# Experts computed for chosen tokens only, from rows sorted by expert in DRAM

### Which function is being tuned?

```python
# heads: for each token, scores among its 16 heads of 16 values
scores = jnp.einsum('bshd,bstd->bsht', q, k) / jnp.sqrt(jnp.float32(HD))
weights = jax.nn.softmax(scores, axis=-1)
attn = jnp.einsum('bsht,bstd->bshd', weights, v)
...
# experts: N = 2048 tokens, E = 64, I = 64, H = 256, TOP_K = 8
logits = x @ gate_w.T
topv, topi = jax.lax.top_k(logits, TOP_K)
rw = jax.nn.softmax(topv.astype(jnp.float32), axis=-1).astype(x.dtype)
W = jnp.zeros((N, E), x.dtype).at[jnp.arange(N)[:, None], topi].set(rw)
gu = jnp.einsum('nh,eih->nei', x, gu_w)
gate, up = (gu[..., :I], gu[..., I:])
inter = jax.nn.silu(gate) * up
inter_w = inter * W[:, :, None]
out = jnp.einsum('nei,ehi->nh', inter_w, dp_w)
sh_inter = jax.nn.silu(x @ sh_gate_w.T) * (x @ sh_up_w.T)
sh_out = sh_inter @ sh_down_w.T
sh_g = jax.nn.sigmoid(x @ sh_gate1_w.T)
out = out + sh_g * sh_out
```

### Which lines change?

The expert loop over all tokens goes. Tokens are handled in two halves of 1024 (eight tiles). For each tile, matmuls with a triangular matrix give each token its rank among the tokens of each chosen expert, and GpSimd writes the tile's rows eight times to a DRAM buffer with 1024 rows reserved per expert (eight indirect DMAs of 128 rows of 1 KB). Each half has its own buffer of 64 x 1024 + 128 rows of 1 KB, which SyncE first fills with zeros. A table gives 128 blocks of 128 rows per half their starting row and expert. A step takes two blocks: SyncE reads four table entries into registers and issues four loads (two of 128 KB of rows, two of 256 KB of weights), TensorE turns the rows and multiplies in f32, without the split, and ScalarE copies the result out and stores 256 KB to a second DRAM buffer. Each half has 64 such steps and four for the shared expert. Then GpSimd gathers eight rows for every token, and VectorE forms the weighted sum. The first half is combined while the second half's blocks run. In the heads, the sum over the 16 value products moves from additions on VectorE and GpSimd to 32 accumulating matmuls with the identity; the probabilities are normalized before it. All tiles now start eight slots apart, and the expert steps begin only when eight tiles are routed.

```diff
+CHUNKS = 2
+ROWS = 1024
+BLOCKS = 128
+PAIRS = BLOCKS // 2
+SHARED = 16 // CHUNKS // 2
+ZERO = 256
+CLEARS = 9
+PLAN = {
+    "project": 0, "v_out": 1, "rotate": 1, "rope": 2, "score_dve": 3, "score0": 3, "score1": 4, "sum0": 5, "sum1": 6,
+    "lower": 7, "exp": 8, "normalize": 9, "value_dve": 9, "value0": 9, "value1": 10, "gather_values": 13, "a_high": 14,
+    "a_low": 15, "output": 16, "residual": 17, "power": 18, "scale": 19, "turn_x": 20, "x_high": 21, "x_low": 22,
+    "logits": 23, "logits_out": 24, "best": 25, "rank": 26, "place": 27, "scatter": 28, "extract": 28,
+    "weigh0": 29, "weigh1": 30, "weigh2": 31,
 }
...
+LAST = 31
+SPACING = 8
+TABLE_AT = PLAN["place"] + 1
+TABLE_LEN = 3
...
+    def _gather_values(self, pe, t):
+        pe.wait_ge(self.pv_dve, t + 1)
+        pe.wait_ge(self.pv_pool, 2 * (t + 1))
         self.wait_bank(pe, "aT", t)
         for kc in range(2):
-            mm = pe.transpose(self.bank("aT", t)[:, P * kc:P * kc + P],
-                              self.a[:, t % 2, 8 * kc:8 * kc + 8, :].rearrange("p h n -> p (h n)"), self.ident[:])
+            for g in range(HEADS):
+                mm = pe.matmul(self.bank("aT")[:, P * kc:P * kc + P],
+                               self.pv[:, g, 8 * kc:8 * kc + 8, :].rearrange("p h n -> p (h n)"), self.ident[:],
+                               start=g == 0, stop=g == HEADS - 1)
         mm.then_inc(self.aT_ready, 1)
...
+    def _rank(self, pe, t):
+        pe.wait_ge(self.masked, t + 1)
+        if t % self.per:
+            pe.wait_ge(self.placed, t)
+        self.wait_bank(pe, "rank", t)
+        pe.matmul(self.bank("rank")[:, 0:EXPERTS], self.tri[:], self.mask[:, t % 2, :], start=True, stop=False)
+        pe.matmul(self.bank("rank")[:, 0:EXPERTS], self.ones[:], self.counts(t), start=False, stop=True).then_inc(self.rank_ready, 1)
...
+            if "scatter" in steps:
+                pool.wait_ge(self.idx_ready, t + 1)
+                pool.wait_ge(self.x_new, t + 1)
+                ch = t // self.per
+                if t % self.per == 0:
+                    pool.wait_ge(self.cleared_rows[ch], 16 * CLEARS)
+                for kk in range(TOP):
+                    pool.indirect_dma_start(self.xs[ch][:], bass.IndirectOffsetOnAxis(self.idx[:, t, kk:kk + 1], 0),
+                                            self.X[:, t, :], None).then_inc(self.scattered[ch], 16)
...
+    def _place(self, dve, t):
+        nc, link = self.nc, self.link
+        dve.wait_ge(self.rank_ready, t + 1)
+        nc.vector.tensor_tensor(self.key[:, t, :], self.bank("rank")[:, 0:EXPERTS], self.mask[:, t % 2, :], ALU.mult).then_inc(self.keyed, 1)
+        if t == self.per:
+            dve.wait_ge(self.tab_ready, 1)
+        nc.vector.tensor_tensor(self.msum[:, (t + 1) % 2, :], self.counts(t), self.mask[:, t % 2, :], ALU.add).then_inc(self.placed, 1)
+        dve.wait_ge(self.keyed, t + 1)
+        link(nc.vector.max(self.pos[:, t, :], self.key[:, t, :]))
+        nc.vector.tensor_scalar(self.idx[:, t, :], self.pos[:, t, :], -1.0, None, ALU.add).then_inc(self.idx_ready, 1)
+        dve.wait_ge(self.placed, t + 1)
...
+class Experts:
+    RING = 4
+    STEPS = PAIRS + SHARED
...
+    def sp(self, sp, n):
+        r = n % self.RING
+        ch, p = divmod(n, self.STEPS)
+        if n >= self.RING:
+            sp.wait_ge(self.y_ready, n - self.RING + 1)
+        if p == 0:
+            sp.wait_ge(self.heads.tab_ready, ch + 1)
+            sp.wait_ge(self.heads.scattered[ch], 16 * TOP * self.heads.per)
+        if self.shared(n):
+            for blk in range(2):
+                sp.dma_start(self.w[:, r, blk, :], self.d["experts"][EXPERTS]).then_inc(self.fetched[r], 16)
+            return
+        places = []
+        for blk in range(2):
+            b = 2 * p + blk
+            row = sp.value_load(self.heads.off[0:1, ch, b:b + 1], min_val=0, max_val=EXPERTS * ROWS)
+            e = sp.value_load(self.heads.exp[0:1, ch, b:b + 1], min_val=0, max_val=EXPERTS - 1)
+            places.append((row, e))
+        for blk, (row, e) in enumerate(places):
+            sp.dma_start(self.xb[:, r, blk, :], self.xs[ch][bass.ds(row, P), :]).then_inc(self.fetched[r], 16)
+            sp.dma_start(self.w[:, r, blk, :], self.d["experts"][bass.ds(e, 1)].rearrange("a p n -> (a p) n")).then_inc(self.fetched[r], 16)
...
+    def pe(self, pe, n):
+        if n < self.N:
+            r = n % self.RING
+            if n >= 1:
+                pe.wait_ge(self.xT_out, n)
+            pe.wait_ge(self.fetched[r], self.fetched_by(n))
+            for blk in range(2):
+                for kc in range(2):
+                    x = self.X[:, self.tile(n, blk), P * kc:P * kc + P] if self.shared(n) else self.xb[:, r, blk, P * kc:P * kc + P]
+                    mm = pe.transpose(self.p_x[:, P * (2 * blk + kc):P * (2 * blk + kc) + P], x, self.ident[:])
+            mm.then_inc(self.turned, 1)
+        m = n - 1
+        if 0 <= m < self.N:
+            r = m % self.RING
+            pe.wait_ge(self.xT_out, m + 1)
+            if m >= 2:
+                pe.wait_ge(self.inter_ready, m - 1)
+            for blk in range(2):
+                for kc in range(2):
+                    mm = pe.matmul(self.p_gu[m % 2][:, P * blk:P * blk + P],
+                                   self.w[:, r, blk, P * kc:P * kc + P], self.xT[:, m % 2, P * (2 * blk + kc):P * (2 * blk + kc) + P],
+                                   start=kc == 0, stop=kc == 1)
+            mm.then_inc(self.gu_ready, 1)
+        m = n - 2
+        if 0 <= m < self.N:
+            r = m % self.RING
+            pe.wait_ge(self.inter_ready, m + 1)
+            if m >= 2:
+                routed, shared = self.routed_before(m - 1)
+                if self.shared(m - 2):
+                    pe.wait_ge(self.shared_out, 2 * shared)
+                else:
+                    pe.wait_ge(self.y_out, routed)
+            if m == 0:
+                pe.wait_ge(self.cleared, 1)
+            for blk in range(2):
+                mm = pe.matmul(self.p_y[m % 2][:, 256 * blk:256 * blk + 256], self.inter[:, m % 2, P * blk:P * blk + P],
+                               self.w[:, r, blk, 256:512], start=True, stop=True)
+            mm.then_inc(self.y_ready, 1)
...
+    def act(self, act, n):
+        nc = self.nc
+        if n < self.N:
+            act.wait_ge(self.turned, n + 1)
+            if n >= 2:
+                act.wait_ge(self.gu_ready, n - 1)
+            nc.scalar.copy(self.xT[:, n % 2, :], self.p_x[:]).then_inc(self.xT_out, 1)
+        m = n - 1
+        if 0 <= m < self.N:
+            act.wait_ge(self.gu_ready, m + 1)
+            if m >= 2:
+                act.wait_ge(self.inter_ready, m - 1)
+            nc.scalar.activation(self.gated[64:128, m % 2, :], self.p_gu[m % 2][0:64, 0:256], ACT.Silu).then_inc(self.gated_ready, 1)
+        m = n - 2
+        if 0 <= m < self.N and not self.shared(m):
+            ch, p = divmod(m, self.STEPS)
+            i = self.routed_before(m)[0]
+            act.wait_ge(self.y_ready, m + 1)
+            if i >= 3:
+                act.wait_ge(self.ystored[i % 3], 16 * (i // 3))
+            nc.scalar.copy(self.yev[:, i % 3, :], self.p_y[m % 2][:]).then_inc(self.y_out, 1)
+            act.wait_ge(self.y_out, i + 1)
+            act.dma_start(self.ys[ch][256 * p:256 * p + 256, :].rearrange("(b s) n -> s b n", s=P),
+                          self.yev[:, i % 3, :].rearrange("p (b n) -> p b n", b=2)).then_inc(self.ystored[i % 3], 16)
...
+    def dve(self, dve, n):
+        nc = self.nc
+        m = n - 1
+        if 0 <= m < self.N:
+            if m == 0:
+                nc.vector.memset(self.inter[64:128], 0.0).then_inc(self.cleared, 1)
+            dve.wait_ge(self.gated_ready, m + 1)
+            if m >= 2:
+                dve.wait_ge(self.y_ready, m - 1)
+            nc.vector.tensor_tensor(self.inter[0:64, m % 2, :], self.gated[64:128, m % 2, :],
+                                    self.p_gu[m % 2][64:128, 0:256], ALU.mult).then_inc(self.inter_ready, 1)
...
+    def gather(self, pool, u):
+        ch = u // self.heads.per
+        if u % self.heads.per == 0:
+            last = (ch + 1) * PAIRS
+            for i in range(3):
+                pool.wait_ge(self.ystored[i], 16 * len(range(i, last, 3)))
+            pool.wait_ge(self.heads.idx2_ready, self.heads.per // 8 * (ch + 1))
+        if u >= 2:
+            pool.wait_ge(self.combined, u - 1)
+        for kk in range(TOP):
+            pool.indirect_dma_start(self.G[:, u % 2, kk, :], None, self.ys[ch][:],
+                                    bass.IndirectOffsetOnAxis(self.heads.idx2[:, u, kk:kk + 1], 0)).then_inc(self.collected[u % 2], 16)
+    def combine(self, dve, u, link):
+        nc, h = self.nc, self.heads
+        ch = u // h.per
+        dve.wait_ge(self.shared_out, 2 * SHARED * (ch + 1))
+        dve.wait_ge(self.collected[u % 2], 16 * TOP * (u // 2 + 1))
+        if u >= 4:
+            dve.wait_ge(self.stored[u % 4], 16 * (u // 4))
```

(178 more changed lines are left out.)

692 lines of the change are left out of this document (259 added, 433 removed).

### What did one profiled run look like?

The page is one execution under the profiler, slowest core; times in us unless marked ns, Lnnn a source line. Parts: engine busy times, 40 slices in busy tenths (PEclk is TensorE's granted clock), DMA queues, the critical chain, the costliest instruction groups (busy, mean ns, idle before and its releaser), DMA issues.

```text
span 1226.3 us, 13999 instructions
## 1 busy us (share of the span) xinstructions
PE 1003.2 (82%) x4268; PEld 767.7 (63%) x4268; DVE 910.7 (74%) x1265; ACT 460.2 (38%) x968; POOL 634.3 (52%) x506
## 2 busy tenths in 40 slices
PE   5999999985633258988979778897879999999996
PEld 4888877753322146766757557675667777767774
DVE  5555444699999988898897988889786556555555
ACT  4323334232110024534535343453534445444442
POOL 0011125476476556786865876686665444443442
PEclk8999999999855569999989898998999999999998
DMA  5200000000000012222212121221223223333230
GB/s 169 64 1 1 1 12 34 2 0 1 0 1 0 1 32 73 91 64 72 91 60 63 67 87 60 74 90 60 73 72 99 90 91 95 101 104 95 91 92 31
DMA packets 28361, 70.65 MB, mean 58 GB/s; under 512 B 4480, under 2 KB 9856, under 8 KB 28288
## 3 DMA queue, kind: packets, MB, share of 16 engines
q1 hardware_dynamic: 28288, 69.76, 18.2%
HBM read 67.65 MB, written 2.10 MB: 57 GB/s over the span
## 4 chain that ended last, share of the span: by engine, by line
PE 37%; DVE 32%; issue 11%; ACT 9%; POOL 6%; ACTq 0%; DVEq 0%; POOLq 0%
PE bank L1435 13%; DVE sb_il L1343 9%; PE bank L1410 9%; PE attention_o L402 4%; ACT sb_ih L1268 3%; PE attention_s L375 3%; DVE sb_pv L1075 3%; ACT sb_guh L1240 3%; DVE sb_pv L1072 2%; DVE sb_X L318 2%; DVE sb_pv L1076 2%; DVE sb_score L1044 2%; PE bank L533 1%; ACT sb_sel L1239 1%; POOL sb_prod L965 1%
## 5 line engine op out<-in xcount | busy, mean ns | idle before, releaser
L1343 DVE TENSOR_TENSOR sb_il<-sb_inter,sb_ih 128x512 fp32r<-128x512 f32 x132 | 172.9, 1310 | 147.9 <-ACT sb_ih L1268 147.3
L1287 POOL TENSOR_TENSOR sb_dl<-sb_w_experts,sb_dh 128x256 fp32r<-128x256 f32 x132 | 111.7, 846 | 285.4 <-ACT sb_dh L1232 284.2
L1410 PE MATMUL bank<-sb_XH,sb_guh 128*128 128x512 f32 x528 | 218.7, 414 | 16.1 <-POOL sb_gul L1295 11.6
L1410 PE MATMUL bank<-sb_XH,sb_gul 128*128 128x512 f32 x528 | 213.5, 404 | 0.0
L1410 PE MATMUL bank<-sb_XL,sb_guh 128*128 128x512 f32 x528 | 213.4, 404 | 0.0
L1232 ACT CAST sb_dh<-sb_w_experts 128x256 fp32r<-128x256 f32 x132 | 53.6, 406 | 339.8 <-PE bank L1435 339.8
L1295 POOL TENSOR_TENSOR sb_gul<-sb_w_experts,sb_guh 128x512 fp32r<-128x512 f32 x132 | 178.0, 1348 | 0.0
L1435 PE MATMUL bank<-sb_ih,sb_dh 128*128 128x512 f32 x264 | 112.7, 427 | 36.9 <-DVE sb_il L1343 36.7
L965 POOL TENSOR_TENSOR sb_prod<-sb_rope 128x1024 f32<-128x1024 f32 x48 | 126.8, 2653 | 18.5 <-DVE sb_rope L1032 16.6
L1410 PEld LDWEIGHTS bank<-sb_XH,sb_guh 128*128 128x128 f32 x528 | 102.9, 195 | 45.0 <-POOL sb_gul L1295 14.0
L1410 PEld LDWEIGHTS bank<-sb_XH,sb_gul 128*128 128x128 f32 x528 | 103.0, 195 | 24.1
(11 more groups left out here) (209 smaller groups left out, 2025.8 us busy)
## 6 DMA issues: line engine op xcount, KB each, us to landing
sb_w_experts<-in_experts SPq DMA_DIRECT2D x132, 448.0 KB, 3.2
sb_xf<-in_xT SPq DMA_DIRECT2D x4, 512.0 KB, 7.1
sb_X<-in_x SPq DMA_DIRECT2D x1, 2048.0 KB, 13.6
out<-sb_y_experts SPq DMA_DIRECT2D x8, 256.0 KB, 2.2
sb_l_wf<-in_l_wqkv SPq DMA_DIRECT2D x1, 768.0 KB, 4.7
sb_wf<-in_wqkv SPq DMA_DIRECT2D x1, 512.0 KB, 5.7
sb_wf<-in_wqkv SPq DMA_DIRECT2D x1, 256.0 KB, 2.8
sb_l_wof<-in_l_wo SPq DMA_DIRECT2D x1, 256.0 KB, 4.6
```

What stands on the lines that cost most here:

```text
L1287: nc.gpsimd.tensor_tensor(dl[:, n % 2], w[:, n % RING, 512:768], dh[:, n % 2].bitcast(F32), ALU.subtract).then_inc(dl_ready, 1)
L1343: nc.vector.tensor_tensor(il[:, i, :], inter[:, i, :], ih[:, i, :].bitcast(F32), ALU.subtract).then_inc(il_ready, 1)
L1410: mm = pe.matmul(dst[:], wt[:, i, 256 * kc + o:256 * kc + o + P], x[:, kc, s], start=m == 0, stop=m == 5)
```

### What were the times without the change?

| | |
|---|---|
| time, median of 3 (lowest to highest) | 1225.43 us (1223.52 to 1232.45) |
| the profiled execution: span | 1226.3 us |
| TensorE (PE) busy | 1003.2 us, 82% of the span |
| VectorE (DVE) busy | 910.7 us, 74% |
| GpSimd (POOL) busy | 634.3 us, 52% |
| ScalarE (ACT) busy | 460.2 us, 38% |
| moved by DMA | 70.65 MB, mean 58 GB/s |
| chain that ended last | PE 37%, DVE 32%, issue 11%, ACT 9%, POOL 6% |

### What was expected?

The old expert loop was taken as bound by TensorE; in its place, a later start of 540 us, 136 steps paced by matmuls plus fetch at 620 us and a 90 us tail sum to 1250 us, range 1110 to 1420 us.

### What happened to the run time?

Run time went up by 23.2%.

The changed kernel takes 1511.4 us (four runs, 1510.4 to 1512.44) against 1224.47 us for the kernel before: a ratio of 1.2324, 95% interval 1.2271 to 1.2377. It is 287 us slower. The profiled execution has a span of 1508.9 us.

What follows compares the result with a forecast made beforehand.

Steps and rivals of the forecast that it cites:

- the start: Before the first expert step: eight routed tiles, about ten tiles' work (515 us), and SyncE's zeros (481 to 590 us); taken as 540 us.
- 136 expert steps: The new expert loop after the start: 4.2 to 5 us a step, 620 us for 136 steps.
- a tail: After the steps: the second half's gathers, eight tiles at some 11 us each, 90 us.
- the fetch loop of the expert steps: In the expert steps: two steps cost one step's matmuls plus one fetch, 4.2 to 5 us a step.
- The fetch: In the steps' loop: register reads, issues and 768 KB landing, estimated at 6 to 7 us.
- TensorE's part: One expert step's TensorE work: about 2.3 us, by the f32 matmul of 379 ns for 256 columns.
- The strongest way to the other side: Reads and issues cost little, fetch lands in 5 us, step 3.8 us; start at 515 us, end near 1112 us.

### Why was the prediction right or wrong?

The forecast was 1250 us, range 1110 to 1420 us, slower rather than faster. The direction was right, but hardly forecast: slower had been given 0.50, faster 0.42. The time, 1511.4 us, lies outside the range. The sum had three terms: the start, 136 expert steps, and a tail.

**Main cause: the fetch loop of the expert steps.** A step's buffers are freed by its last product, two steps behind its first use, so with four buffers a fetch and one step's matmuls follow each other, and two steps share that loop. The prediction named this loop and put it at 4.2 to 5 us a step, 620 us for 136 steps. It measured 6.1 us and 829 us. This term is off by 209 us of the 259 by which the profiled span missed the forecast. The mechanism was right; both parts of the loop were too small. (As they stand, they add up to 4.2 to 4.7 us a step, not 5.)

The fetch was put at 6 to 7 us. One turn of the loop, from a last product to the last product two steps on, shows 8.1: about 2.5 us for SyncE's four register reads, 2.2 us for its issues, 3.4 us until the weights landed. On the mean of the second half's routed steps it was 8.4 us, and another 0.8 until SyncE was free.

TensorE's part was put at 2.3 us, from an f32 matmul of 379 ns at full clock. It was 3.9 us in that turn and 3.5 us on the mean of the second half. At a granted clock of 1.00 (2.4 GHz) it was 2.4 us, close to the forecast; at 0.50 (1.2 GHz) the same work took 4.5 us. From 1010 to 1220 us TensorE, busy 117 of 210 us and idle between steps, was granted 0.76 on the mean: its four transposes took 1.08 us at 0.50 after 3.0 us of idleness, 0.63 us at 1.00 after 1.4 us. On this the Trainium skill says ("TensorE: Matmul & The Clock Gate", section "What's actually happening"): "the default state is throttled, and activity releases the throttle"; the trace agrees.

Shown by runs: a fifth buffer alone brought 1511 us to 1348 us with the same transfers and matmuls; constant addresses instead of the register reads alone brought it to 1352 us; both together to 1242 us (two runs, 1234 and 1251). That is 269 of the 287 us by which the change is slower. Loading only a quarter of the columns brought it to no less than 1418 us, so the volume of the transfers was not what set the pace. What the lower clock costs was not tested by a run of its own.

**The strongest way to the other side** was that register reads and issues cost little and a fetch lands in 5 us. They cost 4.7 us by themselves in that turn, before anything landed. The reads stand one by one on the queue that also issues the loads, and the forecast had no row for them. For this price the Trainium skill gives about 600 ns as the floor of a `tensor_load` ("DMA: Bandwidth & Descriptors", section "Latency and other measured facts"); the trace does not bear that out as a floor, since a read took 269 ns in the median. From one read to the next, with the register instructions behind it, it was 0.55 us.

**The start** was put at 540 us, from VectorE's work on ten tiles and from the zeros that fill the row buffers. It came at 586 us, and for another reason. The zeros went at 342 GB/s and were not in the way: they had ended by about 465 us, and SyncE, which had issued them all, waited 142.1 us for the first half's row writes. VectorE was busy only 174 of 250 us from 340 to 590 us. GpSimd set the pace: per tile, eight row writes, the first of 3.1 us and seven of about 0.96 us, 12.0 us with the gaps, stood between the two score products, and VectorE's softmax needed the second. A tile took 32.3 us. Moved behind that product, a tile took 27.3 us, the first step came 36 us earlier, and the kernel took 1486 us, 25 us less (17 by the spans of the profiled executions, since the steps behind it took 19 us longer). The prediction had no row for GpSimd's writes and left them out of this term. Waiting for eight routed tiles instead of four remains: even so the first step came 100 us later than the expert loop of the kernel before.

**The tail** was put at 90 us, about 11 us for each of the last eight tiles. It measured 94 us, on the chain for each tile as eight gathers of about 0.95 us and their gaps.

**What the change saves** shows only when the loop is loosened: with a fifth buffer and constant addresses a step took 4.2 us, 3.5 us in the second half, where the 16 DMA engines were 0.96 busy. With the row writes moved besides, the kernel took 1204.7 us, 0.98 of the kernel before (0.972 to 0.989).

**What stays open.** In the runs without register reads the blocks are read in order, not by the routing; whether the true order would land as fast was not tried. So no run shows a kernel that follows the routing and is no slower than the kernel before. The value sums on TensorE were not measured alone.

### What carries over to other kernels?

Count how many steps lie between the instruction that frees a buffer and the one that needs the next load in it: of four buffers here, two were in use by the pipeline's depth, and the whole latency of a fetch, reads and issues included, had to fit into the rest. Price everything on the queue that issues loads, since reads of addresses on it are serial with them. Here a fetch was twice as long as a step's own matmuls (8.1 us to 3.9): another buffer gave 163 us, leaving out the reads 160; reading the addresses ahead was not tried. A forecast that takes matmuls at full clock should ask what TensorE is granted when it waits between steps. When the work shrinks and no engine is full afterwards, follow one turn of the chain before changing the volume.

### What did the runs show of the hardware that had not been expected?

- A small VectorE instruction can last as long as the GpSimd instruction beside it. In the changed kernel, the conversion of eight numbers a partition to row indices took 171 ns at best and 2482 ns in the median. The timelines of VectorE and GpSimd show it side by side:

```profile
492.02 2.92 DVE L1107 TENSOR_SCALAR sb_row_index<-sb_position 128x8 int32<-128x8 f32 x1
494.85 2.49 DVE L321 TENSOR_SCALAR sb_X<-sb_y_heads,sb_heads_ln_mv,sb_heads_ln_rstd 128x256 f32<-128x256 f32 x1
```

```profile
491.99 2.92 POOL L951 TENSOR_TENSOR sb_pv<-sb_v_heads,sb_prob_heads 128x1536 f32<-128x1536 f32 x1
494.88 2.31 POOL L945 TENSOR_TENSOR sb_prod<-sb_rope 128x1024 f32<-128x1024 f32 x1
```

  Each ends within 0.2 us of its neighbour. That the two engines exclude each other here was not tested by a run of its own. The Trainium skill ("SBUF — State Buffer", section "SBUF: two separate sides") describes a port pair that one of VectorE and GpSimd holds for a whole instruction in some of their forms. The common ends of these rows fit that; no run here shows that these instructions are of such a form.
- An indirect write of 128 rows of 1 KB took GpSimd 0.96 us, 1.26 us from one to the next, and the first of a tile about 3.1 us. A load with an address from a register took SyncE 0.33 us, about 0.52 us from one to the next.
- The share of busy DMA engines stood at 1.03 while zeros were written in rows of 1 KB, at 342 GB/s (215 to 340 us); reads and writes together reached 330 GB/s at 0.96.
